# Attention steps with a third ring bank, scores head by head, and the 32-row matmuls in one row of eight

## The chip, the cores and the metric

The kernel runs on one core of a Trainium2 chip. The metric is the device time of that core in microseconds (us), the median over runs. The engines are TensorE (PE; its weight loads are shown as PEld), VectorE (DVE), ScalarE (ACT), GpSimd (POOL) and SyncE (SP), which issues the DMAs. All wait for each other by semaphores alone.

## What is computed

Sixteen images of 256 channels by 1024 positions pass through two layers. Layer 0 is a transformer block with 8 heads of width 32; layer 1 is one attention of width 32.

```python
# layer 0, per image: x_flat is [1024, 256]
qkv = layer_norm(x_flat, g1, beta1) @ w_qkv.T
scores = einsum('bhqd,bhkd->bhqk', q, k) * 32 ** -0.5
out = einsum('bhqk,bhkd->bhqd', softmax(scores), v)
y = x_flat + out @ w_proj.T + b_proj
y = y + relu(layer_norm(y, g2, beta2) @ w1.T + b1) @ w2.T + b2
# layer 1: xf is [256, 1024]
f, g, h = wf @ xf + bf, wg @ xf + bg, wh @ xf + bh
x0 = h @ softmax(f.T @ g).T
x = (wv @ x0 + bv) * gamma + x
```

## The kernel before

Each pass of the image loop runs, on the PE, the layer-0 attention of this image, its projection and feed-forward part, and layer 1. In the gaps of the attention it also does the normalisation, the projections and the row maxima of the next image, so one pass holds all kinds of work of two neighbouring images. There is a first part before the loop (`FIRST`), a first pass (`START`), 14 passes of `LOOP`, and a `LAST` pass with no next image.

**The attention steps.** The layer-0 attention is 32 steps: two groups of four heads, two chunks of 512 queries, eight tiles of 128 keys. A step is, for four heads:

- scores: four matmuls (L617) of 97 rows by 128 keys by 512 queries. The 97th row carries minus the maximum. They go in pairs into `lin[:, 0]` and `lin[:, 1]`, two PSUM banks each (`half_scores`).
- exponentials: two ACTIVATEs of 1024 columns (L851, `half_exp`), one for each pair, into `pr`, which has four such places. A pair's scores wait for the exponential of the pair two before, so always one of an earlier step.
- attention and sums (`step_pv`), one step later: four matmuls with 32 columns of `vals` (L636) into `att_o`, and four with 32 columns of ones (L640) into `att_d`. Each matmul of four writes its own 32 partitions.

The notation below: S0 to S3 are the four score matmuls of a step, E0 to E3 the four heads' exponentials, PV the eight 32-column matmuls.

**The ring.** `maxp` has two PSUM banks, and a list of uses passes through them in turn (`ring`). A use is mostly a score matmul whose row maximum only is wanted (L584, read by the DVE's TENSOR_REDUCE L1092); others are the means and variances of the normalisations (L592, L596, fp32), the first query and key projections of the next image (L535, six matmuls, `qk0`; read by ACT at L817 and then by DVE at L1135), the output matmuls of layer 1 (L600, read at L1117), the output projection and the transposes of the maxima. A use waits until the use two before it has been read (`ring_read`). `SPREAD` gives each step 3 to 6 maxima, save for steps 15, 16 and 17, which have none; the others of a step's uses follow them. `beside(part)` issues a quarter of a step's uses: R0 after S0 and S1, R1 after S2 and S3, R2 between the four L636 and the four L640, R3 after these.

**ACT between the exponentials.** `beside(pl, it, s, at)` on ACT puts other work before (0), between (1) or behind (2) the exponentials of step s: among them the copies of `qk0` at steps 12, 14, 15 and 16 (at 0), the copy of `att_o` and `att_d` (`sums_copy`, L858) at (8, 2), (16, 2) and (24, 2), and the logarithm and exponential of the denominators (`den_recip`, L866, L868) at (10, 1), (17, 1) and, right behind the copy, (24, 2).

Of the kernel before, what the change touches and what calls it, by code (L numbers as in the profile page):

```python
# [34 lines left out]
ACT = mybir.ActivationFunctionType  # L35
AX = mybir.AxisListType

P = 128
DH = 32
# [16 lines left out]


class Plan:


    def __init__(self, jobs, segments, places, more=True, previous=True, jobs_before=0, uses_before=0, places_before=0):
        self.jobs, self.segments, self.places = jobs, segments, places
        self.uses = [use for part in segments.values() for use in part]
        self.more, self.previous = more, previous
        self.jobs_before, self.uses_before, self.places_before = jobs_before, uses_before, places_before


def attention_layers(nc, x, wqkv, wproj, w1, w2, wfgh, wv, vecs, out):
# [12 lines left out]
    STEPS = NCH * KT  # L81
    L0_HALVES = GROUPS * STEPS * 2
    HALVES = L0_HALVES + KT
    PV = GROUPS * STEPS + KT
# [74 lines left out]
    def uses_up_to(pl, it, use):  # L159

        return pl.uses_before + it * len(LOOP.uses) + pl.uses.index(use) + 1
# [8 lines left out]
    with ExitStack() as ctx:  # L170
# [51 lines left out]
        lin = ctx.enter_context(nc.psum_tensor("lin", [P, 3, 2, CH], F32))  # L222
        att_o, att_d = lin[:, 2, 0, :], lin[:, 2, 1, :]


# [88 lines left out]
        def columns(n):  # L314
            return slice(n * CH, n * CH + CH)
# [189 lines left out]
        def _(pe):  # L505
# [105 lines left out]

            def half_scores(pl, it, idx, cols):

                if idx >= 2 or pl.previous:
                    pe.wait_ge(exp_done, it * HALVES + idx - 1)
                for i, (k, kt, q, n) in enumerate(cols):
                    last = pe.matmul(lin[:, idx % 2, i, :], k[0:NEG + 1, kt * P:kt * P + P],  # L617
                                     q[0:NEG + 1, columns(n)], start=True, stop=True)
                last.then_inc(scores_ready, 1)

            def step_scores(pl, it, g, s, p):
                n, kt = s // KT, s % KT
                heads = [G * g + 2 * p + i for i in range(2)]
                half_scores(pl, it, (g * STEPS + s) * 2 + p, [(ks[:, h, :], kt, qs[:, h, :], n) for h in heads])

            def step_pv(pl, it, g, s, between=lambda: None):

                n, kt = s // KT, s % KT
                idx = (g * STEPS + s) * 2
                pe.wait_ge(exp_done, it * HALVES + idx + 2)  # L630
                if g + s == 0 and pl.previous:
                    pe.wait_ge(att_copied, it)
                elif kt == 0 and g + n > 0:
                    pe.wait_ge(sums_copied, it * 4 + 2 * g + n)
                for j in range(G):
                    pe.matmul(att_o[j * DH:j * DH + DH, :], vals[:, kt, (G * g + j) * DH:(G * g + j + 1) * DH],  # L636
                              pr[:, (idx + j // 2) % 4, j % 2, :], start=kt == 0, stop=kt == KT - 1)
                between()
                for j in range(G):
                    last = pe.matmul(att_d[j * DH:j * DH + DH, :], ones[:, :],  # L640
                                     pr[:, (idx + j // 2) % 4, j % 2, :], start=kt == 0, stop=kt == KT - 1)
                last.then_inc(pv_done, 1)
# [20 lines left out]
            def image(pl, it):  # L663
# [3 lines left out]
                for s in range(GROUPS * STEPS):  # L667
                    def beside(part):
                        if s != STEPS - 1:
                            ring(pl, it, s, part, 4)  # L670
                        elif part == 1:
                            ring(pl, it, s)
# [12 lines left out]


# [3 lines left out]

                pe.wait_ge(exp_done, it * HALVES + L0_HALVES)
                if pl.more:
                    values(0)
                    ring(pl, it, "turn", 0, 4)
                    values(1)
                    ring(pl, it, "turn", 1, 4)
# [52 lines left out]
                for kt in range(KT + 1):  # L749
                    if kt == 1 and pl.more:  # L750
                        wait_read(pe, pl, it, "k1")
                    if kt < KT:
                        half_scores(pl, it, L0_HALVES + kt, [(g_stack, kt, f_stack, n) for n in range(NCH)])
                    if kt > 0:
                        k = kt - 1
                        idx = L0_HALVES + k
                        pe.wait_ge(exp_done, it * HALVES + idx + 1)
                        for n in range(NCH):
                            pe.matmul(att_o[n * DH:n * DH + DH, :], vals1[:, k, :], pr[:, idx % 4, n, :],  # L759
                                      start=k == 0, stop=k == KT - 1)  # L760
                        for n in range(NCH):
                            last = pe.matmul(att_o[2 * DH + n * DH:3 * DH + n * DH, :], ones[:, :], pr[:, idx % 4, n, :],  # L762
                                             start=k == 0, stop=k == KT - 1)
                        last.then_inc(pv_done, 1)
# [20 lines left out]
        def _(sc):  # L785
# [24 lines left out]
            def qk0_evac(pl, it, name, n):  # L810

                dst, col = (q0_stage, B_QK) if name == "q0" else (k0_stage, B_QK + 2)
                use = (name, n)
                if use == QK0[1] and pl is not FIRST:
                    sc.wait_ge(recip_step, it * 8 + 2)
                sc.wait_ge(ring_ready, uses_up_to(pl, it, use))
                nc.scalar.activation(dst[:, 0, columns(n)], maxp[:, pl.uses.index(use) % 2, :], ACT.Identity,  # L817
                                     bias=bias[:, col:col + 1]).then_inc(qk0_hi, 1)
# [21 lines left out]

            def half_exp(pl, it, idx, scale):
                sc.wait_ge(scores_ready, it * HALVES + idx + 1)

                if idx < 4:
                    if pl.previous:
                        sc.wait_ge(pv_done, it * PV - 3 + idx)
                elif idx < L0_HALVES:
                    sc.wait_ge(pv_done, it * PV + (idx - 4) // 2 + 1)
                elif idx >= L0_HALVES + 4:
                    sc.wait_ge(pv_done, it * PV + GROUPS * STEPS + idx - 4 - L0_HALVES + 1)  # L850
                nc.scalar.activation(pr[:, idx % 4, :, :], lin[:, idx % 2, :, :], ACT.Exp,  # L851
                                     scale=scale).then_inc(exp_done, 1)

# [85 lines left out]
            def image(pl, it):  # L939
                for s in range(GROUPS * STEPS):  # L940
                    beside(pl, it, s, 0)
                    half_exp(pl, it, 2 * s, SCALE)
                    beside(pl, it, s, 1)
                    half_exp(pl, it, 2 * s + 1, SCALE)
                    beside(pl, it, s, 2)
# [30 lines left out]
                for kt in range(KT):  # L976
                    half_exp(pl, it, L0_HALVES + kt, 1.0)

# [20 lines left out]
        def _(ve):  # L999
# [84 lines left out]
            def take(pl, it, use):  # L1084

                kind, idx = use[0], pl.uses.index(use)
                bank = maxp[:, idx % 2, :]
                no = uses_up_to(pl, it, use)
# [224 lines left out]
```

## Time and profile before

| | us |
|---|---|
| median of 3 runs | 4424.14 |
| lowest, highest | 4420.39, 4428.01 |
| the profiled execution | 4417.35 |
| its span, first to last instruction | 4415.6 |

| engine | busy us | share of the span |
|---|---|---|
| PE (matmuls) | 4088.9 | 93% |
| PEld (weight loads) | 2109.5 | 48% |
| DVE | 2576.6 | 58% |
| ACT | 2032.1 | 46% |
| POOL | 413.6 | 9% |

The four stretches of one pass, from one view of the trace: attention 957.85 to 1120.03 us, then the turn to the feed-forward part to 1159.13, feed-forward to 1190.00, and layer 1 to 1224.00. A matmul row of the timeline starts with its weight load where that had to wait, and its end holds the time until the result has landed, so two rows overlap and the PE reads as busy in short waits too. The chain of waits is the better view for these: it follows back what released each piece of work, and a DVE or ACT piece in it is a time in which the PE had run out of work that it was allowed to do.

### The profile page before, as it was taken

Reading aid. Unit: us, or ns where it says so; the run is one execution under the profiler, and the core shown is the slowest. Engines: PE = TensorE matmul, PEld = TensorE weight load, DVE = VectorE, ACT = ScalarE, POOL = GpSimd, SP = SyncE. Lnnn points to the kernel's source line nnn. Section 1 sums busy time; section 2 is a strip of 40 time slices with the busy share of each in tenths; the row PEclk is TensorE's granted clock in tenths of the full one; section 3 lists DMA queues with packets and bytes.
Section 4 is the critical chain, followed back from the end, with each engine's and each line's share of the span. In section 5 each row is a group of like instructions: output and inputs, shape, how many; then the busy total and the mean of one; then the engine's idle time right before and its main releaser. Section 6 shows DMA issues by size and latency. Waiting matters only on the chain.

```text
span 4415.6 us, 49189 instructions
## 1 busy us (share of the span) xinstructions
PE 4088.9 (93%) x19892; PEld 2109.5 (48%) x19892; DVE 2576.6 (58%) x3698; ACT 2032.1 (46%) x2321; POOL 413.6 (9%) x330
## 2 busy tenths in 40 slices
PE   4998999999999998999999999999999989999997
PEld 3345463454635445464454635446354454634534
DVE  2764656656566564656646566565665647566544
ACT  1253544545454453544535454454544545445453
POOL 2100101001010100101001010010101001010000
PEclk9799999999999999998989999899999999999998
DMA  2111101111020111101111011111201111011100
GB/s 79 38 30 41 46 20 39 30 46 41 27 57 23 39 29 41 46 20 39 30 41 46 20 41 27 48 39 32 55 20 39 30 41 46 20 39 30 33 16 10
DMA packets 55186, 158.41 MB, mean 36 GB/s; under 512 B 14800, under 2 KB 17584, under 8 KB 54960
## 3 DMA queue, kind: packets, MB, share of 16 engines
q1 hardware_dynamic: 54960, 155.26, 13.3%
q8 instruction: 158, 2.59, 0.3%
q14 instruction: 68, 0.56, 0.0%
HBM read 36.91 MB, written 16.78 MB: 12 GB/s over the span
## 4 chain that ended last, share of the span: by engine, by line
PE 74%; DVE 15%; ACT 6%; issue 2%; DMA 1%; POOL 1%; SPq 0%; ACTq 0%; POOLq 0%; DVEq 0%
PE maxp L584 16%; PE lin L636 11%; PE lin L640 11%; PE lin L535 11%; PE lin L617 8%; DVE mx L1092 7%; PE maxp L535 4%; PE lin L659 4%; PE lin L759 3%; PE lin L552 2%; DVE xc L1108 2%; ACT pr L851 2%; PE maxp L596 1%; PE maxp L592 1%; ACT pr L931 1%
## 5 line engine op out<-in xcount | busy, mean ns | idle before, releaser
L1092 DVE TENSOR_REDUCE mx<-maxp 128x1 f32<-128x512 f32 x2304 | 1540.5, 687 | 927.0 <-PE maxp L584 911.3
L851 ACT ACTIVATE pr<-lin 128x1024 f32<-128x1024 f32 x1152 | 1146.0, 1021 | 1189.1 <-PE lin L617 1185.8
L584 PE MATMUL maxp<-ks,qs 96*128 96x512 f32 x2304 | 1068.8, 481 | 101.3 <-DVE mx L1092 34.1
L584 PEld LDWEIGHTS maxp<-ks,qs 96*128 96x128 f32 x2304 | 444.0, 197 | 1056.7 <-DVE mx L1092 903.6
L617 PE MATMUL lin<-qs,ks 97*128 97x512 f32 x2304 | 797.3, 436 | 44.2 <-DMA qs<-negm 41.8
L617 PEld LDWEIGHTS lin<-qs,ks 97*128 97x128 f32 x2304 | 440.8, 199 | 326.2 <-issue 170.2
L636 PE MATMUL lin<-pr,vals 128*32 128x512 f32 x4096 | 559.1, 618 | 2.8 <-ACT pr L851 1.2
L640 PE MATMUL lin<-pr,ones 128*32 128x512 f32 x4096 | 549.7, 609 | 0.0
L535 PE MATMUL lin<-act,w_s 128*128 128x512 f32 x1536 | 375.7, 399 | 19.1 <-DVE act L1164 19.1
L659 PE MATMUL lin<-ks,w_s 128*128 128x512 f32 x1024 | 334.0, 407 | 0.0
L535 PEld LDWEIGHTS lin<-act,w_s 128*128 128x128 f32 x1536 | 289.0, 190 | 92.4 <-DVE act L1164 22.6
L1197 DVE TENSOR_TENSOR qs<-pr,ks 128x1024 fp32r<-128x1024 f32 x128 | 156.6, 1223 | 260.0 <-ACT ks L937 260.0
L931 ACT ACTIVATE pr<-lin,bias 128x512 f32<-128x512 f32 x256 | 162.0, 684 | 220.6 <-PE lin L535 220.6
L659 PEld LDWEIGHTS lin<-ks,w_s 128*128 128x128 f32 x1024 | 193.1, 189 | 57.8 <-issue 11.5
L450 POOL TENSOR_TENSOR sq<-y 128x512 f32<-128x512 f32 x32 | 40.9, 1278 | 1834.7 <-DVE y L1128 1834.7
L659 PE MATMUL lin<-qs,w_s 128*128 128x512 f32 x512 | 202.4, 395 | 0.0
L450 POOL TENSOR_TENSOR sq<-xc 128x512 f32<-128x512 f32 x32 | 41.0, 1280 | 1392.5 <-DVE sq L1076 1273.0
L759 PE MATMUL lin<-pr,vals 128*32 128x512 f32 x512 | 162.4, 718 | 6.0 <-ACT pr L851 4.2
L640 PEld LDWEIGHTS lin<-pr,ones 128*32 128x32 f32 x4096 | 89.8, 109 | 161.9 <-issue 161.9
L762 PE MATMUL lin<-pr,ones 128*32 128x512 f32 x512 | 162.2, 718 | 0.0
L636 PEld LDWEIGHTS lin<-pr,vals 128*32 128x32 f32 x4096 | 82.2, 109 | 165.7 <-issue 116.5
L937 ACT CAST ks<-pr 128x1024 fp32r<-128x1024 f32 x128 | 134.3, 1049 | 4.1
(119 smaller groups left out, 3303.8 us busy)
## 6 DMA issues: line engine op xcount, KB each, us to landing
qs<-xc SPq DMA_DIRECT2D x192, 128.0 KB, 2.3
ks<-y SPq DMA_DIRECT2D x192, 128.0 KB, 2.4
qs<-act SPq DMA_DIRECT2D x192, 128.0 KB, 2.3
ks<-act SPq DMA_DIRECT2D x192, 128.0 KB, 2.3
xc<-in_x SPq DMA_DIRECT2D x16, 1024.0 KB, 4.9
xin<-in_x SPq DMA_DIRECT2D x16, 1024.0 KB, 7.0
out_y<-y SPq DMA_DIRECT2D x32, 512.0 KB, 2.8
xc<-in_w SPq DMA_DIRECT2D x2, 512.0 KB, 4.8
```

The lines of the kernel that those rows point to most:

```text
L535: last = pe.matmul(dst, w[:, a, t, cols], src[:, b, t, tok], start=i == 0, stop=i == len(products) - 1)
L584: last = pe.matmul(bank, q[:, t * P:t * P + P], k[:, columns(n)], start=True, stop=True)
L617: last = pe.matmul(lin[:, idx % 2, i, :], k[0:NEG + 1, kt * P:kt * P + P], q[0:NEG + 1, columns(n)], start=True, stop=True)
L636: pe.matmul(att_o[j * DH:j * DH + DH, :], vals[:, kt, (G * g + j) * DH:(G * g + j + 1) * DH], pr[:, (idx + j // 2) % 4, j % 2, :], start=k ...
L640: last = pe.matmul(att_d[j * DH:j * DH + DH, :], ones[:, :], pr[:, (idx + j // 2) % 4, j % 2, :], start=kt == 0, stop=kt == KT - 1)
L659: last = pe.matmul(pair(name)[:, m, :], w2_s[:, a, k, m * P:m * P + P], b[:, k, :], start=k == 0 and i == 0, stop=k == HT - 1 and i == 2)
L759: pe.matmul(att_o[n * DH:n * DH + DH, :], vals1[:, k, :], pr[:, idx % 4, n, :], start=k == 0, stop=k == KT - 1)
L762: last = pe.matmul(att_o[2 * DH + n * DH:3 * DH + n * DH, :], ones[:, :], pr[:, idx % 4, n, :], start=k == 0, stop=k == KT - 1)
L851: nc.scalar.activation(pr[:, idx % 4, :, :], lin[:, idx % 2, :, :], ACT.Exp, scale=scale).then_inc(exp_done, 1)
L931: nc.scalar.activation(hid32[:, e, :], pair(f"up{n}_{j}")[:, e, :], ACT.Relu, bias=bias[:, B_FFN + 2 * j + e:B_FFN + 2 * j + e + 1]).then_ ...
L1092: V.tensor_reduce(mx[:, n, item:item + 1], bank, AX.X, ALU.max).then_inc(ring_read, 1)
L1197: V.tensor_tensor(hid_lo[:, 2 * j:2 * j + 2, :], pr[:, j, :, :], hid_hi[:, 2 * j:2 * j + 2, :].bitcast(F32), ALU.subtract).then_inc(hid_sp ...
```

## The change

The ring gets a third bank in the attention steps, the second half of `lin[:, 1]`. `ring_banks` assigns the banks: a use of a numbered segment (an attention step) takes the one of three banks that has been unused longest, a use of another segment one of the first two; a use waits until the earlier use of its own bank has been read. The scores have the three banks left, one head each: `head_scores` writes head by head in turn and waits for the exponential of the head three before; `head_exp` is one ACTIVATE of 512 columns for each head. `step_pv` issues its eight matmuls with nothing between, and the ring's pieces stand elsewhere: R0 after S1, R1 after S2, R2 after S3, R3 after PV. Before `values(1)` there is one wait more, for the last ring use of the attention. Layer 1 keeps its pairs.

```diff
+def ring_banks(segments):
+    banks, earlier, held = [], [], {}
+    for name, part in segments.items():
+        for _ in part:
+            bank = min(range(3 if isinstance(name, int) else 2), key=lambda b: held.get(b, -1))
+            banks.append(bank)
+            earlier.append(held.get(bank))
+            held[bank] = len(banks) - 1
+    return banks, earlier
...
-                    bank = maxp[:, idx % 2, :]
-                    before = uses_up_to(pl, it, use) - 1
-                    if idx == 0 and pl is not FIRST:
-                        pe.wait_ge(ring_read, before)
-                    elif idx > 0 and (pl is not FIRST or idx > 1):
-                        pe.wait_ge(ring_read, before - 1)
+                    bank = ring_bank(pl, idx)
+                    if pl.earlier[idx] is not None:
+                        pe.wait_ge(ring_read, uses_up_to(pl, it, pl.uses[pl.earlier[idx]]))
...
+            def head_scores(pl, it, g, s, j):
+                n, kt, unit = s // KT, s % KT, (g * STEPS + s) * G + j
+                if unit >= 3:
+                    pe.wait_ge(exp_done, it * EXPS + unit - 2)
+                elif pl.previous:
+                    pe.wait_ge(exp_done, it * EXPS - (unit < 2))
+                h = G * g + j
+                pe.matmul(score_banks[unit % 3], ks[0:NEG + 1, h, kt * P:kt * P + P], qs[0:NEG + 1, h, columns(n)],
+                          start=True, stop=True).then_inc(scores_ready, 1)
...
                 for j in range(G):
                     pe.matmul(att_o[j * DH:j * DH + DH, :], vals[:, kt, (G * g + j) * DH:(G * g + j + 1) * DH],
-                              pr[:, (idx + j // 2) % 4, j % 2, :], start=kt == 0, stop=kt == KT - 1)
-                between()
+                              probabilities(unit + j), start=kt == 0, stop=kt == KT - 1)
...
-                    for p in range(2):
-                        step_scores(pl, it, s // STEPS, s % STEPS, p)
-                        beside(p)
-                    if s > 0:
-                        step_pv(pl, it, (s - 1) // STEPS, (s - 1) % STEPS, lambda: beside(2))
+                    head_scores(pl, it, s // STEPS, s % STEPS, 0)
+                    head_scores(pl, it, s // STEPS, s % STEPS, 1)
+                    beside(0)
+                    head_scores(pl, it, s // STEPS, s % STEPS, 2)
+                    if s != STEPS - 1:
+                        beside(1)
+                    head_scores(pl, it, s // STEPS, s % STEPS, 3)
+                    if s == STEPS - 1:
+                        beside(1, 2, 3)
                     else:
                         beside(2)
-                    beside(3)
+                    if s > 0:
+                        step_pv(pl, it, (s - 1) // STEPS, (s - 1) % STEPS)
+                    if s != STEPS - 1:
+                        beside(3)
...
+            def head_exp(pl, it, unit):
+                sc.wait_ge(scores_ready, it * EXPS + unit + 1)
...
+                nc.scalar.activation(probabilities(unit), score_banks[unit % 3], ACT.Exp,
+                                     scale=SCALE).then_inc(exp_done, 1)
```

On the PE, in a step with five maxima (step 20 and its neighbours), before. `lin<-qs,ks` is a score, `maxp<-ks,qs` a maximum's matmul, 32x512 the 32-column matmuls:

```order
L617 MATMUL lin<-qs,ks 128x512 x2
L584 MATMUL maxp<-ks,qs 128x512
L617 MATMUL lin<-qs,ks 128x512 x2
L584 MATMUL maxp<-ks,qs 128x512
L636 MATMUL lin<-pr,vals 32x512 x4
L584 MATMUL maxp<-ks,qs 128x512
L640 MATMUL lin<-pr,ones 32x512 x4
L584 MATMUL maxp<-ks,qs 128x512 x2
```

The same step after (L643 is a score, L607 a maximum, L665 and L668 the 32-column matmuls; `lin<-ks,qs` is a maximum in the third ring bank):

```order
L643 MATMUL lin<-qs,ks 128x512 x2
L607 MATMUL maxp<-ks,qs 128x512
L643 MATMUL lin<-qs,ks 128x512
L607 MATMUL lin<-ks,qs 128x512
L643 MATMUL lin<-qs,ks 128x512
L607 MATMUL maxp<-ks,qs 128x512
L665 MATMUL lin<-pr,vals 32x512 x4
L668 MATMUL lin<-pr,ones 32x512 x4
L607 MATMUL maxp<-ks,qs 128x512
```

One maximum moved from between the 32-column matmuls to before them, and one from behind S3 to before it. (The second maximum behind PV is the next row in the list.)

On ACT, from step 24 to step 26, before:

```order
L858 COPY sq<-lin 128x2x512
L866 ACTIVATE sq<-sq 128x512
L868 ACTIVATE sq<-sq 128x512
L851 ACTIVATE pr<-lin 128x1024 x3
L875 CAST act<-sq 128x512
```

and after:

```order
L897 COPY sq<-lin 128x2x512
L905 ACTIVATE sq<-sq 128x512
L907 ACTIVATE sq<-sq 128x512
L883 ACTIVATE pr<-lin 128x512 x6
L914 CAST act<-sq 128x512
```

Nothing moved here; three exponentials of 1024 columns became six of 512, behind the same copy, logarithm and exponential.

On the PE at steps 15 to 17, after. `maxp<-nrm` is `qk0`, `lin<-ident,mxc` the transpose of the maxima:

```order
L557 MATMUL maxp<-nrm,wqkv_s 128x512 x6
L643 MATMUL lin<-qs,ks 128x512 x4
L611 MATMUL lin<-ident,mxc 32x128
L557 MATMUL maxp<-nrm,wqkv_s 128x512 x6
L665 MATMUL lin<-pr,vals 32x512 x4
L668 MATMUL lin<-pr,ones 32x512 x4
L643 MATMUL lin<-qs,ks 128x512 x4
```

The four scores of such a step stand together, as before; S3 now has only two scores between itself and S0.

## Rows read from the trace of the kernel before

**Rows 1.** The page: busy time by engine, then the chain that ended last, by engine.

```profile
PE 4088.9 (93%) x19892; PEld 2109.5 (48%) x19892; DVE 2576.6 (58%) x3698; ACT 2032.1 (46%) x2321; POOL 413.6 (9%) x330
...
PE 74%; DVE 15%; ACT 6%; issue 2%; DMA 1%; POOL 1%; SPq 0%; ACTq 0%; POOLq 0%; DVEq 0%
```

**Rows 2.** Attention and turn: stretch, length, then engines, PEclk, DMA share, GB/s.

```profile
957.85:1120.03 162.18, 156.81 (x814) 64.54 (x812) 112.87 (x168) 83.41 (x94) 22.87 (x18) 0.98 0.13 32
1120.03:1159.13 39.10, 34.86 (x168) 27.61 (x168) 21.44 (x31) 18.18 (x23) 2.53 (x2) 1.00 0.00 1
```

**Rows 3.** Chain in order of time: start, length, engine; a step of five maxima.

```profile
1071.53 0.99 PE lin L636 x8
...
1074.42 0.70 DVE mx L1092
...
1076.36 1.00 PE lin L636 x8
```

**Rows 4.** The same view, a step of four maxima.

```profile
1006.71 0.99 PE lin L636 x8
1007.70 0.42 PE maxp L584
...
1010.96 1.00 PE lin L636 x8
```

**Rows 5.** The same view at step 15, where nothing stands between the 32-column matmuls.

```profile
1042.23 0.99 PE lin L636 x8
1043.22 0.86 PE lin L640 x8
```

**Rows 6.** The same view at step 28, whose ring holds a mean.

```profile
1101.08 0.99 PE lin L636 x8
...
1104.60 1.30 DVE xc L1108 x2
...
1106.43 1.00 PE lin L636 x8
```

**Rows 7.** Groups by form: busy us, mean ns of one, then idle before. ACT only.

```profile
L851 ACT ACTIVATE pr<-lin 128x1024 f32<-128x1024 f32 x1152 | 1146.0, 1021 | 1189.1 <-PE lin L617 1185.8
L931 ACT ACTIVATE pr<-lin,bias 128x512 f32<-128x512 f32 x256 | 162.0, 684 | 220.6 <-PE lin L535 220.6
...
L823 ACT ACTIVATE act<-lin,bias 128x1024 fp32r<-128x1024 f32 x32 | 35.6, 1113 | 73.8 <-PE lin L535 73.5
...
L833 ACT COPY sq<-lin 128x512 f32<-128x512 f32 x16 | 9.3, 580 | 1.2 <-PE lin L762 1.2
```

**Rows 8.** Timeline: start, length, engine, and idle before; scores, exponentials, a maximum.

```profile
1069.62 0.63 PE L617 MATMUL lin<-qs,ks 97*128 97x512 f32 x2
1070.29 2.08 ACT L851 ACTIVATE pr<-lin 128x1024 f32<-128x1024 f32 x2 [3.35 <-PE lin L617]
...
1070.33 0.50 PE L584 MATMUL maxp<-ks,qs 96*128 96x512 f32 x1
```

**Rows 9.** The chain where the projection `qk0` is read by ACT.

```profile
1020.95 0.70 ACT xc L817
```

**Rows 10.** Timeline of ACT at steps 24 and 25: the copy and the next exponentials.

```profile
1083.67 1.01 ACT L858 COPY sq<-lin 128x1024 f32<-128x1024 f32 x1 [1.65 <-PE lin L640]
...
1085.91 1.00 ACT L851 ACTIVATE pr<-lin 128x1024 f32<-128x1024 f32 x1
```

**Rows 11.** Timeline at step 0, busy time of steps 0 to 2, chain at step 1.

```profile
960.90 0.50 PE L584 MATMUL maxp<-ks,qs 96*128 96x512 f32 x1 [1.60 <-DVE mx L1092]
...
957.85:969.70 11.85, 9.84 (x33) 3.95 (x32) 8.42 (x12) 4.34 (x5) 0.00 (x0) 0.71 0.01 2
...
963.70 1.87 PE lin L636 x8
```

**Rows 12.** The chain where the DVE's wait begins: first of 18 steps longer than their matmuls.

```profile
970.72 0.99 PE lin L636 x8
...
975.56 1.00 PE lin L636 x8
```

More of the change, by code:

```diff
@@ L63, in __init__ @@
         self.uses = [use for part in segments.values() for use in part]
+        self.banks, self.earlier = ring_banks(segments)
         self.more, self.previous = more, previous
@@ L81, in attention_layers @@
     STEPS = NCH * KT
-    L0_HALVES = GROUPS * STEPS * 2
-    HALVES = L0_HALVES + KT
+    L0_EXPS = GROUPS * STEPS * G
+    EXPS = L0_EXPS + KT
     PV = GROUPS * STEPS + KT
@@ L223, in attention_layers, with ring_bank, probabilities @@
         att_o, att_d = lin[:, 2, 0, :], lin[:, 2, 1, :]
+        score_banks = (lin[:, 0, 0, :], lin[:, 0, 1, :], lin[:, 1, 0, :])
+        def ring_bank(pl, idx):
+            return lin[:, 1, 1, :] if pl.banks[idx] == 2 else maxp[:, pl.banks[idx], :]
+        def probabilities(unit):
+            return pr[:, unit // 2 % 4, unit % 2, :]
         vec_loaded = sem("vec_loaded")
@@ L567, in ring @@
                     kind, idx = use[0], pl.uses.index(use)
-                    bank = maxp[:, idx % 2, :]
-                    before = uses_up_to(pl, it, use) - 1
-                    if idx == 0 and pl is not FIRST:
-                        pe.wait_ge(ring_read, before)
-                    elif idx > 0 and (pl is not FIRST or idx > 1):
-                        pe.wait_ge(ring_read, before - 1)
+                    bank = ring_bank(pl, idx)
+                    if pl.earlier[idx] is not None:
+                        pe.wait_ge(ring_read, uses_up_to(pl, it, pl.uses[pl.earlier[idx]]))
+                    elif pl is not FIRST:
+                        pe.wait_ge(ring_read, uses_up_to(pl, it, pl.uses[0]) - 1)
+                        if pl.banks[idx] == 2 and pl.previous:
+                            pe.wait_ge(exp_done, it * EXPS)
                     image = image_next(pl, it)
@@ L610, in ring, with layer1_scores, step_pv @@
                     last.then_inc(ring_ready, 1)
[L612 to L618, printed above, removed]
+            def head_scores(pl, it, g, s, j):
[7 more added lines that the diff above has]
+                          start=True, stop=True).then_inc(scores_ready, 1)
+            def layer1_scores(it, kt):
+                if kt >= 2:
+                    pe.wait_ge(exp_done, it * EXPS + L0_EXPS + kt - 1)
+                for n in range(NCH):
+                    last = pe.matmul(lin[:, kt % 2, n, :], g_stack[0:NEG + 1, kt * P:kt * P + P],
+                                     f_stack[0:NEG + 1, columns(n)], start=True, stop=True)
                 last.then_inc(scores_ready, 1)
-            def step_scores(pl, it, g, s, p):
+            def step_pv(pl, it, g, s):
                 n, kt = s // KT, s % KT
[L623 to L630, printed above, removed]
+                unit = (g * STEPS + s) * G
+                pe.wait_ge(exp_done, it * EXPS + unit + G)
                 if g + s == 0 and pl.previous:
@@ L689, in up @@
                     hidden_up(f"up{n}_{j}", n, j)
-                pe.wait_ge(exp_done, it * HALVES + L0_HALVES)
+                attention_uses = [use for s in range(GROUPS * STEPS) for use in pl.segments[s]]
+                pe.wait_ge(exp_done, it * EXPS + L0_EXPS)
                 if pl.more:
@@ L694, in image @@
                     ring(pl, it, "turn", 0, 4)
+                pe.wait_ge(ring_read, uses_up_to(pl, it, attention_uses[-1]))
+                if pl.more:
                     values(1)
@@ L752, in image @@
                     if kt < KT:
[L753 removed]
+                        layer1_scores(it, kt)
                     if kt > 0:
                         k = kt - 1
[L756 to L757 removed]
+                        pe.wait_ge(exp_done, it * EXPS + L0_EXPS + k + 1)
                         for n in range(NCH):
[L759 removed]
+                            pe.matmul(att_o[n * DH:n * DH + DH, :], vals1[:, k, :], pr[:, k % 4, n, :],
                                       start=k == 0, stop=k == KT - 1)
                         for n in range(NCH):
[L762 removed]
+                            last = pe.matmul(att_o[2 * DH + n * DH:3 * DH + n * DH, :], ones[:, :], pr[:, k % 4, n, :],
                                              start=k == 0, stop=k == KT - 1)
@@ L816, in qk0_evac @@
                 sc.wait_ge(ring_ready, uses_up_to(pl, it, use))
-                nc.scalar.activation(dst[:, 0, columns(n)], maxp[:, pl.uses.index(use) % 2, :], ACT.Identity,
+                nc.scalar.activation(dst[:, 0, columns(n)], ring_bank(pl, pl.uses.index(use)), ACT.Identity,
                                      bias=bias[:, col:col + 1]).then_inc(qk0_hi, 1)
@@ L976, in image @@
                 for kt in range(KT):
[L977 removed]
+                    layer1_exp(it, kt)
             for n in range(NCH):
@@ L1086, in take @@
                 kind, idx = use[0], pl.uses.index(use)
-                bank = maxp[:, idx % 2, :]
+                bank = ring_bank(pl, idx)
                 no = uses_up_to(pl, it, use)
```

34 lines of the change are left out of this document (16 added, 18 removed).

## The prediction

> **What bounds the kernel now.** I read the page first, then the chain of waits, then the timeline of one attention, and last the groups by form. The page shows the PE busy for 93% of the span, and the chain that ended last runs 74% on the PE, 15% on DVE and 6% on ACT [rows 1]. So the kernel is bound by the PE, with short waits. Of the 266 us of one pass of the loop, 162.2 are layer-0 attention [rows 2], and the change touches nothing else. In it DVE is busy for 112.9 us and ACT for 83.4, so neither is the bound by its sum.
>
> What a step costs on the PE can be read from the starts of L636 in the chain. With four maxima a step takes 4.25 us, from 1006.71 to 1010.96 [rows 4]: eight score matmuls (four scores, four maxima) at a pitch of 0.235 us, two rows of 32-column matmuls at 0.99, and something more. The maximum that follows a row of 32-column matmuls takes 0.42 instead of 0.235 [rows 4], so going back to full width costs 0.19. 8 x 0.235 + 2 x 0.99 + 2 x 0.19 = 4.24, as measured. Such a step has no wait at all.
>
> With five maxima the step would be 4.48, and it takes 4.83, from 1071.53 to 1076.36 [rows 3]. The 0.35 is the ring: R0 of the next step waits until DVE has read the maximum two uses earlier, a TENSOR_REDUCE of 0.70, and the released maximum's weight load is then exposed too (0.50 until it has ended, where a pair of scores takes 0.63, that is 0.40 behind one pitch [rows 8]). By the same subtraction 18 of the 30 steps from step 2 on are longer than their matmuls, the first by 0.58 (970.72 to 975.56, four maxima [rows 12]), one with a mean by 0.45 (1101.08 to 1106.43 against three maxima and a mean, 4.90 [rows 6]), the worst by 0.70. All 18 together are 8.4 us per image.
>
> **The change: the row of eight.** It removes a return to full width and a second entry. Where the two rows of four already follow each other, they take 0.99 and 0.86 [rows 5]. So today's 0.99 + 0.42 + 0.99 + 0.42, with two maxima in it, becomes 0.99 + 0.86 + 0.42 + 0.235: 2.82 against 2.51, 0.32 less with rounding. There are 28 such places in each of 15 images (steps 15, 16, 17 and the last PV have none) and 14 in the last, 434 in all: **139 us less**. The PE bounds these steps, so this counts in full where no new wait takes it back.
>
> **The third bank.** A use now waits for the read of the one three before. I walked a step of five maxima through, from S0 = 0: S1 0.235, R0 0.47, S2 0.705, R1 0.94, S3 1.175, R2 1.41, PV 1.645, R3 at 3.71 and 3.945, next S0 at 4.18. DVE reads each 0.40 after its start, one every 0.66. The two of R3 are read by 4.82 and 5.48; R1 of the next step needs the first of these at 5.12 and R2 the second at 5.59. Both are ready, the second within the 0.14 that a released matmul loses (0.04 to the weight load, 0.10 to the matmul [rows 8]). The step takes 4.18 with no wait. A mean holds its bank for 1.30 instead of 0.70 [rows 6], and R2 then waits 0.25; the one step with six maxima waits 0.45. With some 0.1 at four more, 1.7 of the 8.4 us stay: **6.7 us less per image**.
>
> **The new wait: scores behind exponentials of the same step.** S3 reuses the bank of S0, so it waits for E0 of its own step; until now the pair waited for one of the step before. The price hangs on the length of an exponential of 512 columns, which the trace doesn't have. The bounds: half of the 1021 ns of one with 1024 columns is 510; the ACTIVATE of 512 columns from PSUM with a bias takes 684 [rows 7]. I take 600, since the bias makes 1113 of 1021 at 1024 columns, and 684 less that 92 is 592; a plain copy of 512 columns takes 580 [rows 7]. Now the walk: S0 ends at 0.40 (the pair of 0.63 less its pitch), ACT begins 0.04 later [rows 8], E0 is done at 1.04, the weight load of S3 starts at 1.08 and its matmul at 1.18. Its slot in a step of four or five maxima is 1.175. So it costs nothing, just so; every 0.01 that the exponential is longer costs 0.01 in some 28 steps. With 684 it would be 28 x 0.08 = 2.3 us per image, with 510 there is some air.
>
> "Optimizing Scalar/DVE Operations" in the Trainium skill's page Perfetto Trace Analysis speaks against many short instructions where the engine is saturated: it gives ScalarE about 51 ns of access overhead on PSUM, profiled at about twice that. By it I estimate (1021 - 102) / 2 + 102 = 562 ns, and the sum would be the same, as S3 would be free 0.04 before its slot. The rows agree that ACT isn't saturated: four exponentials at a pitch of 0.5 are 2.0 us of a step of 4.
>
> The cover is gone where S3 stands nearer to S0 or where ACT starts late:
> - Steps 16 and 17 have no ring, so S3's slot is 0.705: 0.47 late in step 16. Behind step 16's PV stands the copy of 1.01 [rows 10], which puts E0 of step 17 back: 0.91.
> - Steps 12, 14 and 15 begin on ACT with the read of `qk0`, 0.70 [rows 9]: E0 starts 0.4 later, S3 is 0.41, 0.41 and, with no ring use before it, 0.85 late.
> - Step 25 follows the copy, logarithm and exponential, 2.24 us from 1083.67 to 1085.91 [rows 10]. The copy waits for PV in step 24, which ends at 3.66. E0 of step 25 starts at 5.92, S3 at 6.66, and its slot (three maxima, S0 at 3.945) is 4.885: **1.78 us late**. Before, the same delay met pairs with a step of air, and cost nothing.
> - Step 9 behind the other copy 0.23, step 31 with three maxima 0.24, and steps 10 and 18 about 0.1 each.
>
> Together 5.5 us per image, against 0.5 that steps 16 to 18 wait for ACT today: **5.0 us more**. Ring and exponentials together give 6.7 - 5.0 = 1.7, in 15 images 26 us.
>
> **The last image** has no ring in steps 16 to 31, save the projection and norm: 14 steps x 0.47 = 6.6 us more, and 1.4 for step 25, less 1 for the ring waits of its first half: 7 us more.
>
> **The clock.** Steps 0 to 2 run partly at the lower of the PE's two clocks, 1.2 GHz: the granted share over them is 0.71, a row of four takes 1.87 instead of 0.99, and this follows waits, the longest 1.60 us [rows 11]. A wait of 1.78 us in step 25 is as long. Bounds: nothing, or a stretch like that one, (1 - 0.71) x 2 x 11.85 = 6.9 us at the lower clock, which loses 3.4. I take 2 us per image, since not every image should meet it: **30 us more**.
>
> **Sum.** 139 + 26 - 7 - 30 = 128 us less. The profiled execution took 4417.35, 6.8 below the median of the runs: 4289 on its own scale, **4296** on that of the median.
>
> **The rivals.**
> - *The clock holds in step 25.* For it: in the turn to the feed-forward part the PE is idle for 4.2 of 39.1 us, and the clock stays up, at 1.00 [rows 2]. Against: rows 11. The sum is then 158 us: 4266.
> - *The exponential of one head is longer than its cover.* At 684 ns it costs 2.3 us in 15 images, 35 us: 4331. For it: the four now compete with the waits of each, and the margin is zero. Against: the bias explains the 684 [rows 7].
> - *The row of eight gives only half.* If the second row of four took 0.99 in its new place, 434 x 0.13 = 56 us are missing: 4352. Against: rows 5.
> - *Slower than before.* The waits of steps 12 to 17, six in 27 us, and that of step 25 bring the lower clock over the whole of both stretches. 27 + 8 us of matmuls at half speed take 35 us more per image in place of the 2 assumed, 15 x 33 = 495: 4790. It decides from the point where the lower clock costs more than 2 + 128 / 15 = 10.5 us per image, that is 21 us granted at 1.2 GHz beyond today's. For it: seven new waits. Against: each but one is below 1 us, and today's 18 waits of 0.33 to 0.70 cost no clock: the granted 0.98 of the whole attention is 3.2 us missing [rows 2], and steps 0 to 2 alone account for 3.4 [rows 11].
>
> **How the numbers follow.** Forecast 0.45, with a range of its own of 4280 to 4312. The clock holds 0.20, the longer exponential 0.18, half of the row of eight 0.05, slower 0.08, and 0.04 for mixtures that end near no change. The range from 4252 to 4352 takes in the first four and leaves out 12%, and a bit at their edges. About 0.2%, 9 us, is what a measurement of this kernel can tell from no change. Faster 0.89, the same 0.03, slower 0.08.
>
> **What would show it.** In the profile of the changed kernel: the eight 32-column matmuls in 1.85 us and steps of five maxima in 4.2 us would show the first two terms. ACT's exponentials would show a mean of 0.60 us; DVE's share of the chain falls from 15% to some 11%, and ACT's grows. Step 25 would hold a wait of the PE for ACT of 1.8 us, with the lower clock behind it in many images. A mean of 0.68 for the exponentials, waits for ACT in plain steps of four or five maxima, or a PEclk under 0.9 in the attention would make the prediction wrong.

## The result

The changed kernel takes 4250.75 us, the median of 4 runs (4248.07 to 4251.28), against 4422.27 us of the kernel before, run beside it: a ratio of 0.961, with a 95% interval of 0.9593 to 0.9626. That is 171.5 us less, where 128 were forecast, and 1.3 us below the lower end of the range of 4252 to 4352. The direction was right, the size too small, and the reason is in what follows.

The page of the changed kernel, busy time and the chain by engine, to be read beside [rows 1]:

```profile
PE 3925.0 (92%) x19892; PEld 2128.6 (50%) x19892; DVE 2500.9 (59%) x3698; ACT 2095.4 (49%) x3345; POOL 413.9 (10%) x330
...
PE 77%; DVE 11%; ACT 7%; issue 2%; DMA 1%; POOL 1%; SPq 0%; ACTq 0%; POOLq 0%; DVEq 0%
...
L883 ACT ACTIVATE pr<-lin 128x512 f32<-128x512 f32 x2048 | 1077.8, 601 | 820.2 <-PE lin L643 817.8
```

DVE's share of the chain fell from 15% to 11%, as forecast, ACT's rose from 6% to 7%, and the exponential of one head takes 601 ns. The span is 166.1 us shorter (4415.6 to 4249.5). The starts of the first row of 32-column matmuls of neighbouring images lie 267.1 us apart before, on the mean of the 13 distances between loop passes, and 256.0 after. These distances run from 265.6 to 270.1 before, and after from 255.9 to 256.3 in all of them.

The chain through a step with five maxima, after (start, length, engine), to be read beside [rows 3]. L665 and L668 are the 32-column matmuls, L607 the maxima, L643 the scores:

```profile
1024.57 1.00 PE lin L665 x8
1025.57 0.86 PE lin L668 x8
1026.42 0.43 PE lin L607
1026.85 0.23 PE maxp L607
1027.09 0.47 PE lin L643 x2
1027.56 0.23 PE maxp L607
1027.79 0.23 PE lin L643
1028.02 0.24 PE lin L607
1028.26 0.26 PE lin L643
1028.51 0.24 PE maxp L607
1028.75 1.00 PE lin L665 x8
```

No DVE piece is left in it, and the step takes 4.18 us instead of 4.83. S3 is the score at 1028.26: 0.26 instead of 0.235, so the wait for E0 of its own step costs 0.02 to 0.03 here. (0.235 us is the distance of two score matmuls that wait for nothing.)

The forecast's worst wait, steps 24 to 26, in the same view:

```profile
1037.08 1.00 PE lin L665 x8
1038.08 0.90 PE lin L668 x8
...
1039.00 1.02 ACT sq L897
...
1040.05 0.64 ACT sq L905
...
1041.24 0.59 ACT pr L883
...
1041.88 0.50 PE lin L643
1042.38 0.23 PE maxp L607
1042.60 1.86 PE lin L665 x8
1044.47 1.63 PE lin L668 x8
```

The chain leaves the PE for the copy, logarithm, exponential and E0, and comes back with S3. Behind it both rows of four run at half speed, 1.86 and 1.63, as the forecast allowed for.

What it did not see is the start of the attention. The window of steps 0 to 2, after (length, busy time of PE, PEld, DVE, ACT and POOL, then granted clock); in [rows 11] the same steps take 11.85 us and the clock is 0.71:

```profile
925.02:936.50 11.48, 10.11 (x55) 4.62 (x55) 10.08 (x16) 6.79 (x13) 0.00 (x0) 1.00 0.01 3
```

The lower clock is gone there. In the 14 loop passes the distance from the first to the second row of 32-column matmuls is 4.0 in each pass after, and 4.9 to 7.8, mean 6.0, before; the part from the last row of one image to the first of the next is 1.0 shorter. About half of that, 0.46, lies between the last 32-column matmul of layer 1 and the first row. The rest lies ahead of it, in a stretch whose granted clock is 0.926 before and 0.934 after, on the mean.

### The profile page after: what moved, and what is told of

It reads as the page before. It is cut to its first block, busy times and chain, and to the rows that moved or that the text cites. A ratio compares the mean times of both kernels' runs of the same rounds, so it can differ in the third digit from the quotient of the medians.

```text
span 4249.5 us, 51218 instructions
## 1 busy us (share of the span) xinstructions
PE 3925.0 (92%) x19892; PEld 2128.6 (50%) x19892; DVE 2500.9 (59%) x3698; ACT 2095.4 (49%) x3345; POOL 413.9 (10%) x330
## 4 chain that ended last, share of the span: by engine, by line
PE 77%; DVE 11%; ACT 7%; issue 2%; DMA 1%; POOL 1%; SPq 0%; ACTq 0%; POOLq 0%; DVEq 0%
PE lin L665 12%; PE lin L557 12%; PE lin L668 10%; PE lin L643 10%; PE maxp L607 10%; DVE mx L1133 5%; PE lin L687 4%; PE lin L607 4%; PE lin L794 3%; PE maxp L557 3%; PE lin L651 2%; PE lin L574 2%; ACT pr L883 2%; PE maxp L619 1%; ACT pr L970 1%
## 5 line engine op out<-in xcount | busy, mean ns | idle before, releaser
L883 ACT ACTIVATE pr<-lin 128x512 f32<-128x512 f32 x2048 | 1077.8, 601 | 820.2 <-PE lin L643 817.8
L1133 DVE TENSOR_REDUCE mx<-maxp 128x1 f32<-128x512 f32 x1671 | 1095.3, 682 | 549.1 <-PE maxp L607 546.1
L643 PE MATMUL lin<-qs,ks 97*128 97x512 f32 x2048 | 776.9, 426 | 64.2 <-ACT pr L883 59.0
L607 PE MATMUL maxp<-ks,qs 96*128 96x512 f32 x1671 | 737.0, 460 | 52.2 <-DVE mx L1133 22.4
L1133 DVE TENSOR_REDUCE mx<-lin 128x1 f32<-128x512 f32 x633 | 431.5, 682 | 269.4 <-PE lin L607 267.0
L665 PE MATMUL lin<-pr,vals 128*32 128x512 f32 x4096 | 558.5, 618 | 0.0
L668 PE MATMUL lin<-pr,ones 128*32 128x512 f32 x4096 | 545.3, 605 | 0.0
L643 PEld LDWEIGHTS lin<-qs,ks 97*128 97x128 f32 x2048 | 382.3, 190 | 322.6 <-ACT pr L883 206.4
L607 PEld LDWEIGHTS maxp<-ks,qs 96*128 96x128 f32 x1671 | 322.4, 197 | 420.4 <-DVE mx L1133 316.9
L668 PEld LDWEIGHTS lin<-pr,ones 128*32 128x32 f32 x4096 | 135.1, 112 | 317.1 <-issue 317.1
L607 PE MATMUL lin<-ks,qs 96*128 96x512 f32 x633 | 276.2, 436 | 0.1
L891 ACT ACTIVATE pr<-lin 128x1024 f32<-128x1024 f32 x128 | 129.2, 1023 | 190.0 <-PE lin L651 190.0
L607 PEld LDWEIGHTS lin<-ks,qs 96*128 96x128 f32 x633 | 119.0, 188 | 185.4 <-DVE mx L1133 130.7
```

The source lines that it names most:

```text
L607: last = pe.matmul(bank, q[:, t * P:t * P + P], k[:, columns(n)], start=True, stop=True)
L643: pe.matmul(score_banks[unit % 3], ks[0:NEG + 1, h, kt * P:kt * P + P], qs[0:NEG + 1, h, columns(n)], start=True, stop=True).then_inc(scor ...
L668: last = pe.matmul(att_d[j * DH:j * DH + DH, :], ones[:, :], probabilities(unit + j), start=kt == 0, stop=kt == KT - 1)
L883: nc.scalar.activation(probabilities(unit), score_banks[unit % 3], ACT.Exp, scale=SCALE).then_inc(exp_done, 1)
L891: nc.scalar.activation(pr[:, kt % 4, :, :], lin[:, kt % 2, :, :], ACT.Exp).then_inc(exp_done, 1)
L1133: V.tensor_reduce(mx[:, n, item:item + 1], bank, AX.X, ALU.max).then_inc(ring_read, 1)
```

## The experiments

Each ran beside the kernel before on the same chip. The changes of time are given against the 4250.75 us of the changed kernel, unless said otherwise. The changed kernel itself was not timed again, and the median of the kernel before was between 4414.1 and 4422.3 us from one occasion to the next, so a few microseconds between two experiments are not settled by the times alone. The distances between rows of 32-column matmuls are means over the loop passes of the profiled run.

**e1: The third bank taken back.**

```diff
-            bank = min(range(3 if isinstance(name, int) else 2), key=lambda b: held.get(b, -1))
+            bank = min(range(2), key=lambda b: held.get(b, -1))
```

> The changed kernel with its ring back on two banks in every step; the third bank stands idle, all else as changed. Theory: the third bank gave two things, the ring waits (5.8 us per loop image by the step lengths before and after) and the start of the attention, where steps 0 and 1 no longer hold a long wait of the PE for DVE and the lower clock behind it is gone (2.6 us per image). Both come back: 4251 + 15 x 8.4 = 4377 us, with the granted clock below 1 around steps 0 to 2. Rival (the start was helped by the shorter exponentials, which let ACT copy att_o earlier, or by chance of timing): only the ring waits return, 4251 + 15 x 5.8 = 4338, and the clock stays up at the start.

4525.5 us (4518.8 to 4533.6), 1.0242 times the kernel before (1.0227 to 1.0257). Both theories expected far less: the rest of the change without the third bank is slower than the kernel before by 106 us. In the chain a step with five maxima takes 4.84 us, as long as before, though its two rows of four stand together:

```profile
1100.04 0.99 PE lin L665 x8
1101.03 0.86 PE lin L668 x8
1101.89 0.45 PE maxp L607
...
1102.36 0.70 DVE mx L1133
...
1103.11 0.50 PE maxp L607
...
1104.88 0.99 PE lin L665 x8
```

Everything that the row of eight saves in such a step is waited for again behind it; and the waits of S3 come on top. A pass is 7.1 us longer than in the kernel before: 1.3 of them at steps 16 and 17, 3.1 at step 25 with the lower clock behind its wait, and 2.4 at steps 4 to 15, where 9 of the 14 loop passes meet the lower clock at step 13. The lower clock is back at the start, and the mean granted clock is 0.943 against 0.957.

**e2: The third bank taken back in steps 0 and 1 alone.**

```diff
-            bank = min(range(3 if isinstance(name, int) else 2), key=lambda b: held.get(b, -1))
+            bank = min(range(3 if isinstance(name, int) and name > 1 else 2), key=lambda b: held.get(b, -1))
```

> The changed kernel with a ring of two banks in attention steps 0 and 1 alone, three from step 2 on. Theory (third bank at the start): the lower clock at steps 1 and 2 returns in most images, 15 x 2.6 = 40 us, 4291. Rival (exponentials, or timing): below 4256, and the distance between the first two rows of 32-column matmuls stays near 4.0 us.

4303.7 us (4302.9 to 4304.8), 53 us more than the changed kernel, from two steps in 32. From step 2 on every distance agrees with the changed kernel's to 0.03 us, save step 2 itself, which is 0.14 shorter. The first distance is 5.98 instead of 4.00, and the piece ahead of it is 1.6 longer. The PE's timeline in steps 0 and 1 (idle time in brackets):

```profile
934.31 0.50 PE L607 MATMUL maxp<-ks,qs 96*128 96x512 f32 x1
936.24 0.50 PE L607 MATMUL maxp<-ks,qs 96*128 96x512 f32 x1 [1.43 <-DVE mx L1133]
...
938.24 0.80 PE L607 MATMUL maxp<-ks,qs 96*128 96x512 f32 x1 [0.36 <-DVE mx L1133]
...
939.82 1.94 PE L665 MATMUL lin<-pr,vals 128*32 128x512 f32 x8
```

A wait of 1.43 us for DVE, and at 938.24 the maximum already takes 0.80 instead of 0.50. In the changed kernel the waits of the same place are 0.52 and 0.67 and the clock stays at 1.00. So the third bank in steps 0 and 1 is worth 53 us with the rest of the change in place, and the shorter exponentials, which this kernel has too, don't help there. Of the 3.4 us per pass 3.0 lie in steps 0 to 2. The other 0.4 lie ahead of them, up to the last 32-column matmul of layer 1, where the granted clock is 0.920 against 0.934: the edit touches nothing there, but the lower clock of layer 1 lasts longer.

**e3: The row of eight taken back.** `step_pv` gets its `between` again, and R2 goes there:

```diff
+                between()
                 for j in range(G):
                     last = pe.matmul(att_d[j * DH:j * DH + DH, :], ones[:, :],
...
```

> The changed kernel with the ring piece R2 back between the four matmuls with vals and the four with ones; three ring banks and scores head by head stay. Theory: each of 434 places costs 0.32 again, 139 us: 4390. Rival (part of the 0.32 was hidden by waits for ACT and DVE that now end later): 4340 or less.

4354.0 us (4351.7 to 4359.5), 103 us more; the theory expected 139, the rival 90 or less, so it lies between them. Plain steps follow the theory: 4.50 instead of 4.18 with five maxima, 4.27 instead of 3.93 with four. But step 4 to 5 is shorter than in the changed kernel, 4.49 against 4.96, and so is the piece between two images by 1.1: there DVE is late, and a ring use between the rows of four gives it a row's time to catch up. And 8 of the 14 loop passes don't meet the lower clock at step 25, though S3 waits 1.57 or 1.58 us there in every pass: 5.17 on the mean against 5.57, 6 us in all.

**e4: The row of eight alone, in the kernel before.**

```diff
+                    beside(2)
                     if s > 0:
-                        step_pv(pl, it, (s - 1) // STEPS, (s - 1) % STEPS, lambda: beside(2))
-                    else:
-                        beside(2)
+                        step_pv(pl, it, (s - 1) // STEPS, (s - 1) % STEPS)
```

> The kernel before with one change, R2 moved from between the 32-column matmuls to before them; ring of two banks, scores in pairs. If the row of eight is worth its 139 us by itself: 4283. If the two-bank ring takes it back, since R2 then stands 0.24 behind R1 and waits until R0 has been read (about 0.3 us in each of 28 steps, 126 us): about 4409.

4453.2 us, 1.0049 times the kernel before (1.0019 to 1.008). Its ten runs lie in two groups, three at 4406 to 4421 with a granted clock of 0.96 and seven at 4451 to 4455 with 0.95, so the same program has two times, 45 us apart, and they go with the clock. Only the faster group has a profile. In neither group is much left of 139 us. The chain, from the profile of a run of 4406 us:

```profile
1076.03 0.99 PE lin L636 x8
1077.03 0.86 PE lin L640 x8
1077.89 0.44 PE maxp L584
...
1078.35 1.99 DVE mx L1091 x3
...
1080.38 0.49 PE maxp L584
1080.88 0.97 PE lin L636 x5
```

Between two rows of eight DVE now has to read three maxima one behind the other, 1.99, before R2 may be written, and the step takes 4.85 again. With R2 between the rows of four, its read stood beside the second of them. So the row of eight alone gives 13 us at most in the faster group and costs 34 in the other. The rest of the change without the row of eight is e3: 0.9855 times the kernel before (0.984 to 0.987), 65 us less. Together they give 171.5, more than the two alone.

**e6: The wait at the start taken out of the kernel before.** Two maxima fewer in step 0, one more in steps 8 and 9:

```diff
-    SPREAD = {1: (4, 4, 4, 5, 4, 4, 4, 4, 4, 4, 4, 5,
+    SPREAD = {1: (2, 4, 4, 5, 4, 4, 4, 4, 5, 5, 4, 5,
```

> The kernel before with two maxima fewer in step 0 (2 instead of 4) and one more each in steps 8 and 9; work is the same. In step 0 DVE is held by the reciprocals, and the ring's two banks make the PE wait for it up to 1.6 us. Theory (it is this wait that brings the lower clock to steps 0 to 2): without it the clock stays up at the start, 1 to 2.6 us per image, 4380 to 4407. Rival (the lower clock there is what layer 1 leaves behind, whatever step 0 does): 4419 within 5 us, with the lower clock at the same place.

4378.7 us against 4414.1 of the kernel before beside it, 0.992 times (0.9906 to 0.9935): 35 us for two maxima moved. The timeline of the PE at the start shows no wait above half a microsecond, and the first row at full speed:

```profile
954.49 0.73 PE L617 MATMUL lin<-qs,ks 97*128 97x512 f32 x2 [0.18 <-ACT pr L851]
...
955.89 0.73 PE L617 MATMUL lin<-qs,ks 97*128 97x512 f32 x2 [0.45 <-ACT pr L851]
...
956.92 1.07 PE L636 MATMUL lin<-pr,vals 128*32 128x512 f32 x8
```

The first distance is 4.80 in all passes, where it was 4.9 to 7.8. Steps 8 and 9 are 0.58 longer each. A pass is 2.5 us shorter. The lower clock has left the start in all passes, in a kernel with two ring banks and exponentials of 1024 columns: what the two kernels without it have in common is that the long wait is gone. It is the same place as the third bank's gain at the start, but not the same gain: the lighter step 0 gives most of it once more in the changed kernel, as e9 shows.

**e5: ACT's detour at step 24 moved.** The logarithm and exponential of the denominators go from behind step 24's copy to the middle of step 25, the three quotient pieces on DVE from step 25 to 26:

```diff
-                 25: [("quotient", 1, 0, i) for i in range(3)], 26: [("heads", 1, 0)],
+                 26: [("quotient", 1, 0, i) for i in range(3)] + [("heads", 1, 0)],
...
-  ((1, 0), STEPS + KT, (STEPS + KT, 2), (STEPS + KT + 2, 1))):
+  ((1, 0), STEPS + KT, (STEPS + KT + 1, 1), (STEPS + KT + 2, 2))):
```

> The changed kernel with the logarithm and exponential of the denominators of group 1, chunk 0 moved on ACT from behind step 24's copy to the middle of step 25 (and the quotient on DVE from step 25 to 26). E0 of step 25 then waits for the copy alone. Theory (the 1.5 us by which step 25 is late stands for ACT's queue, and the lower clock behind it for that wait): S3 of step 25 is about 0.5 late instead of 1.8, the row of 32-column matmuls behind it takes 0.99 again instead of 1.86, together 1.3 + 1.6 us in 16 images, 47 us: 4204. Rival (the clock falls there for another reason): only 21 us, 4230.

4232.9 us (4227.8 to 4234.3), 18 less. Step 24 to 25 takes 4.21 instead of 5.55, step 25 to 26 3.93 instead of 5.57: the lower clock there went with the wait in all 14 passes, 1.6 us, as the theory says. But the time is near the rival's 4230, for reasons that neither named: DVE's load in step 26 makes the next distance 5.32 instead of 4.27, and the lower clock meets the start of the attention again in 3 of the 14 passes (first distance 6.5 there and 4.0 in the others), behind the same waits of 0.52 and 0.67 as in those.

**e7: S3 one place later.** R2 goes ahead of S3:

```diff
                     if s != STEPS - 1:
-                        beside(1)
+                        beside(1, 2)
                     head_scores(pl, it, s // STEPS, s % STEPS, 3)
```

> The changed kernel with S3 one place later, behind R2: S0 S1 R0 S2 R1 R2 S3 PV. E0 has 0.24 us more before S3 needs it. Theory (S3's wait costs nothing in plain steps of four maxima, 0.3 to 0.4 in steps 9, 12, 14 and 25; and R2, now earlier, waits 0.26 for DVE in six steps with five maxima): 1 us less and 1.6 us more per image, 4251 to 4262. Rival (S3 waits a little in every plain step): 0.05 in 25 steps and more, 4235 or less.

4303.6 us (4300.7 to 4306.7), 53 more. The theory had the direction and not the size. The chain in a step with five maxima:

```profile
1044.97 0.23 PE maxp L607
1045.20 0.48 PE lin L607
1045.68 0.24 PE lin L643
1045.92 0.99 PE lin L665 x8
```

R2 waits 0.24 for its bank (0.48 at 1045.20), and not in six steps: 14 of the distances are 0.22 to 0.25 longer and one 0.46, those with a mean, a variance or `qk0` included. S3 takes 0.24 where it took 0.26, so the new wait cost 0.02 in a plain step, and a place later buys no more than that. The lower clock moved as well. 7 of the 14 passes meet it at the start (first distance 4.98 on the mean against 4.00), and only 4 at step 25 (4.39 against 5.57), where S3 still waits 1.35 in every pass. In these steps the kernel has no spare quarter microsecond on DVE's side.

**e8: DVE's load of step 26 spread**, on top of the edit at step 24: one maximum moved from step 26 to 25, and the first quotient piece to the end of step 25 (`pad` leaves a place empty ahead of it).

```diff
+                 25: [("pad", 1, 0)] * 3 + [("quotient", 1, 0, 0)],
+                 26: [("quotient", 1, 0, 1), ("quotient", 1, 0, 2), ("heads", 1, 0)],
```

> The kernel of e5 with step 26's new DVE load spread: the first of the three quotient pieces at the end of step 25, and one maximum moved from step 26 to step 25. In e5 steps 26 to 27 took 5.32 us against 4.27 in the changed kernel, a wait for DVE. Theory: this wait goes (1.0 us in 16 images) and S3 of step 25, with one more maximum ahead of it, finds E0 0.2 earlier done: 4233 - 19 = 4214. Rival (the wait moves to step 27, as the heads' low part is late for the projection): 4228 or more.

4227.4 us (4225.9 to 4231.1), 5 less than without the spread, with ranges that overlap; between the two theories, next to the rival's. The distance gives back half, 4.77 against 5.32 with the edit at step 24 alone and 4.27 in the changed kernel. The lower clock still meets the start in 2 of 14 passes, and the piece between two images is 113.3 against 112.6.

**e9: The lighter step 0 in the changed kernel**, the edit to `SPREAD` as above.

> The changed kernel with two maxima fewer in step 0, as in e6 for the kernel before. In the changed kernel steps 0 and 1 still hold waits for DVE of 0.52 and 0.67 us, with no lower clock behind them. Theory (what the third bank gave at the start, and what e6 gave, are the same gain, the wait and the lower clock behind it): only the rest of these waits is left to win, 15 x 0.5 to 1.2, 4233 to 4243, and not the 36 us of e6. Rival (two separate gains): 4215.

4225.0 us (4224.4 to 4226.8), 26 less. More than the 8 to 18 expected, less than the 36 that two separate gains would give. The lower clock at steps 1 and 2 was gone already, and what fell is the piece between two images, 110.6 against 112.6, less 0.6 of the first distance. Step 25 meets the lower clock in fewer passes, 10 of 14 and 4.98 on the mean against 5.57, without any edit there. S3's wait is the same in all of them. In a pass without the lower clock:

```profile
1799.12 0.50 PE L643 MATMUL lin<-qs,ks 97*128 97x512 f32 x1 [1.58 <-ACT pr L883]
...
1799.78 1.07 PE L665 MATMUL lin<-pr,vals 128*32 128x512 f32 x8
```

So a wait of this length doesn't bring the lower clock each time.

**e10: Both**, the edits of the last two.

> Both edits, of e8 and e9, in one kernel. If they add, the sum of their gains over the changed kernel: about 4203. If the lower clock that comes with layer 1 shifts in time and meets step 0 again in some images, as it did in e5, 10 to 20 us above that.

4198.8 us (4196.8 to 4199.6), 0.9498 times the kernel before (0.9485 to 0.9511) and 52 us less than the changed kernel. The gains alone are 23 and 26, so they add. Here no loop pass meets the lower clock in the attention at all, and the images lie 252.5 to 253.1 us apart. This is the fastest version. Its chain at step 26 still shows where the next gain lies:

```profile
1035.96 0.45 PE maxp L608
...
1036.44 0.69 DVE mx L1134
1037.13 0.60 DVE act L1233
1037.73 0.61 DVE mx L1134
...
1038.38 0.49 PE maxp L608
```

The low part of the heads (L1233) stands between two maxima on DVE while the PE waits for the second.

## Why the prediction fell short

- **What bounds the kernel** held, but "a step with five maxima waits 0.35" was used only from step 2 on. Steps 0 and 1 were left out of the 18 steps, though their wait of 1.60 us stood in [rows 11]. It was read there as an example for the price of a new wait, and not as a cost that the third bank would remove. That is the step that failed. The third bank in steps 0 and 1 alone is worth 53 us in the changed kernel, and the same wait removed by other means 35 us in the kernel before. In the profiled executions the start gained 1.7 us in the first distance beyond the row of eight and 1.0 ahead of it, 2.7 x 15 = 40 us: near the 43 missing. Half of the 1.0 is the shorter lower clock of layer 1, for which the forecast had no term either.
- **The row of eight**, 0.32 at each of 434 places: right in plain steps (4.50 against 4.18), 103 us and not 139 over all, since a split row helps where DVE is late and the lower clock at step 25 is met in fewer passes with it. And it stood in the sum as if it were independent. It is not: without the third bank it gives next to nothing. The sentence "The PE bounds these steps, so this counts in full where no new wait takes it back" holds only behind the third bank, which the sum took as a separate 6.7 us per image. From the second row of a pass to its last the kernel gained 8.2 us, and the forecast comes to 8.3 there: that sum was right, but what each part is worth depends on the other.
- **The third bank's walk** was right to 0.01 us for five maxima (4.18). The six-maxima step takes 4.76: the forecast had 4.415 at full pace and 0.45 of wait, 4.87. Step 4 to 5 is longer than before, 4.96 against 4.83, with a mean, the low part of x0 and six reads one behind the other on DVE; the forecast had at most 0.1 for it.
- **The length of an exponential**, the least certain number: 600 taken, 601 measured. That it came so near is partly luck: the 92 ns put down to the bias are read from an ACTIVATE with another function that also writes another type, and no run tests the bias alone. The estimate from the overhead on PSUM that the Trainium skill gives (Perfetto Trace Analysis, "Optimizing Scalar/DVE Operations"), 562, was too short by 39 ns. It would have given the same sum. The wait of S3 in a plain step is 0.02, in reach of "nothing, just so".
- **The uncovered places** came near the walk: steps 16 and 17 at 3.47 and 3.98, where 3.47 and 3.91 were forecast, and step 25 with 1.84 of wait against 1.78 (5.55 less the 3.71 of its matmuls). At steps 12, 14 and 15 S3 came 0.26, 0.32 and 0.73 late, less than the 0.41, 0.41 and 0.85 forecast.
- **The clock at step 25**: forecast 2 us per image, measured 1.6, in all passes. Moving the detour took wait and lower clock away together. The wait alone does not decide it: in e3, e7 and e9 it stands in every pass, and the lower clock follows in 6, 4 and 10 of 14.
- **The last image** takes 1.7 us more in its attention, from its first to its last row of 32-column matmuls. The forecast had 14 x 0.32 less and 7 more, so 2.5 more.
- **The scale.** Of the 43 us, 5 are the profiled execution before, which lies 5 us lower against its median than the one after does.
- **The rivals**: that the clock would hold at step 25 did not happen. That the waits of steps 12 to 17 bring it down did not either; but e1 ended slower than the kernel before, with the same scores and a two-bank ring. The rival on the slower side named the PE's waits for ACT alone. They are 4.4 of the 7.1 us in e1, the clock behind step 25 included, but the changed kernel has them too, and what it gains over e1 is the ring's.

What stays open is what decides on the lower clock beside the wait: why it returns to the start in some passes of e5, e7 and e8 and in none of the changed kernel, why it follows the wait of step 25 in some passes only, why the first distance runs from 4.9 to 7.8 in the kernel before though its wait is 1.60 in every pass, and why e4 has two times. It goes with where the lower stretches of layer 1 end, which differ from pass to pass in these kernels. No run separates that.

## What to carry to other kernels

When a change removes work from between two waits, look at what the work was hiding: here a ring use between two rows gave another engine its time, and only one more buffer made the closed row worth anything. List the waits of every stretch that a new buffer touches, the start and the end of a loop body too, and price each with the clock that may follow it. A wait of one and a half microseconds was worth 2 to 3.5 us per image here, and two units of work moved to another step were the cheapest way out of it.

## What the runs showed of the hardware

- At the start of the attention, half speed stood behind a wait of the PE of 1.60 us (the kernel before) or 1.43 (e2) in all 14 loop passes, and in none where no wait is above 0.48 (e6, e9, e10). The granted clock of steps 0 to 2 is 0.71 in the kernel before and 1.00 in the changed kernel.
- The length of the wait doesn't decide it alone. Behind the same waits of 0.52 and 0.67 us half speed came in no pass of the changed kernel, in 3 of 14 of e5 and in 2 of 14 of e8. Behind the same 1.57 to 1.59 us at step 25 it came in 14 of 14 passes of the changed kernel, in 10 of e9 and in 6 of e3.
- The same program can have two times: 4406 to 4421 us at a granted clock of 0.96 and 4451 to 4455 at 0.95 (e4). What sorts its runs into the two stays open.
- Two rows of four 32-column matmuls take 0.99 and 0.86 us when they stand together. Going to them costs 0.13 and going back to full width 0.19 to 0.20, whether fp32 pairs or single matmuls follow.
- A matmul whose weight load is released late loses 0.10 us beyond the wait itself, 0.50 in the rows above against 0.39 to 0.40 of one that waits for nothing, and another 0.04 passes from the release to the weight load.
